# A graph kernel in three stages: one edge lot moved from the propagation to the adjacency stage, first norm and order flags relocated, four accumulator banks

**Profile.** How to read it: one execution, slowest core, us unless ns; L and a number is a source line. 1 busy time by engine, 2 the same in 40 slices (tenths; PEclk the granted TensorE clock), 3 DMA queues, 4 the chain that set the end, 5 groups by cost and what they waited for, 6 DMA issues and landing times. The chain is left out here.

```text
span 3601.0 us, 105324 instructions
## 1 busy us (share of the span) xinstructions
PE 2535.1 (70%) x35364; PEld 2213.0 (61%) x35364; DVE 2736.7 (76%) x5976; ACT 1352.9 (38%) x4059; POOL 2418.8 (67%) x2008
## 2 busy tenths in 40 slices
PE   1576655666656529989989899895577777787772
PEld 0354444444444418888888888884577777676772
DVE  6877777777777736666666766666899998999997
ACT  1544333334434311111111111111566666666662
POOL 3188888778888755777777777777355555555552
PEclk9965555555555559999999999997788888988885
DMA  8444333443452229999999999994666666666662
GB/s 288 173 162 160 152 123 153 161 161 142 159 148 83 99 112 377 396 365 397 395 364 395 381 401 395 380 395 180 229 232 216 237 221 223 235 229 230 224 235 65
DMA packets 228302, 870.94 MB, mean 242 GB/s; under 512 B 89443, under 2 KB 148707, under 8 KB 183074
## 3 DMA queue, kind: packets, MB, share of 16 engines
q1 hardware_dynamic: 167130, 728.90, 53.6%
q10 hardware_dynamic: 9768, 96.89, 6.8%
q0 software_dynamic: 51232, 42.56, 3.8%
HBM read 670.80 MB, written 197.52 MB: 241 GB/s over the span
## 5 line engine op out<-in xcount | busy, mean ns | idle before, releaser
L710 POOL DMA_INDIRECT slot_table<-w_pay,w_slot x1568 | 1824.5, 1164 | 605.1 <-issue 394.7
L1224 PE MATMUL pL<-p_parts,p_adj 128*128 128x144 bf16 x12250 | 817.1, 229 | 121.9 <-DVEq L1266 63.6
L1224 PEld LDWEIGHTS pL<-p_parts,p_adj 128*128 128x128 bf16 x12250 | 792.5, 99 | 143.2 <-issue 141.6
L1036 PE MATMUL pA<-ohk,ohb 128*128 128x98 bf16 x3200 | 343.1, 276 | 389.8 <-DVE ohk L999 312.8
L1600 ACT ACTIVATE h_all<-c_rows,c_ac 128x48 f32<-128x48 f32 x2401 | 561.1, 323 | 79.7 <-DVE c_ac L1569 79.7
L1036 PEld LDWEIGHTS pA<-ohk,ohb 128*128 128x128 bf16 x3200 | 259.9, 134 | 507.0 <-issue 357.6
L1476 POOL TENSOR_TENSOR c_msg<-c_msg 128x637 f32<-128x637 f32 x196 | 233.1, 1189 | 440.6 <-DVE c_msg L1538 440.6
L1072 ACT ACTIVATE adj<-pA 128x392 bf16<-128x392 f32 x800 | 353.0, 493 | 395.9 <-PE pA L1036 390.6
L797 ACT ACTIVATE w_hid<-w_pH,b1c 96x512 f32<-96x512 f32 x196 | 133.9, 683 | 785.2 <-PE w_pH L745 785.2
L1675 PE MATMUL cG<-c_tabp,c_ohT 128*128 128x81 bf16 x7056 | 374.4, 223 | 4.8 <-DVE c_msg L1538 2.6
L1675 PEld LDWEIGHTS cG<-c_tabp,c_ohT 128*128 128x128 bf16 x7056 | 350.5, 113 | 6.4 <-DVE c_msg L1538 3.1
(11 more groups left out here) (277 smaller groups left out, 3142.1 us busy)
## 6 DMA issues: line engine op xcount, KB each, us to landing
p_adj<-adj_table SPq DMA_DIRECT2D x250, 1568.0 KB
c_lanes<-lane_table SPq DMA_DIRECT2D x150, 768.0 KB, 6.6
adj_table<-adj ACTq DMA_DIRECT2D x50, 1568.0 KB
c_rows<-slot_table SPq DMA_DIRECT2D x255, 255.0 KB, 4.1
slot_table<-zero SPq DMA_DIRECT2D x42, 1249.5 KB
c_lanes<-lane_table SPq DMA_DIRECT2D x50, 832.0 KB
w_attr<-in_edge_attr_dram SPq DMA_DIRECT2D x49, 640.0 KB
slot_table<-w_pay,w_slot POOLq DMA_INDIRECT x1568
```

Source lines behind the costliest of these rows:

```text
L710: pool.indirect_dma_start(slotT, bass.IndirectOffsetOnAxis(ap=slot[:, t:t + 1], axis=0), pay[:, t, :], None, bounds_check=SLOTS - 1, oob_i ...
L1036: m = nc.tensor.matmul(pA[:, n % 2, j * KG:(j + 1) * KG], ohb[:, b % OB, g * (PT // 2) + j, :], ohk[:, b % OB, g * (PT // 2) + j, :])
L1224: x_ = nc.tensor.matmul(pL[:, half, o * H3:(o + 1) * H3], adj[:, q, n * P:(n + 1) * P], parts[:, n, :, :].rearrange("p t f -> p (t f)"), s ...
```

**Timings so far.**

| what | before |
|---|---|
| time, median of 3 (range) | 3607.06 us (3606.85 to 3611.03) |
| profiled execution: time, span | 3602.99 us, 3601.0 us |
| busy share of the span | PE 70%, DVE 76%, ACT 38%, POOL 67% |
| adjacency stage, VectorE's first one-hot; first scatter; last scatter starts | 118.83; 162.74; 1324.64 us |
| propagation, first scatter; VectorE's last update; last scatter starts | 1377.34; 2483.34; 2516.12 us |
| first norm on VectorE, in the propagation's program | 2488.92 to 2503.40 us |
| order flags on VectorE | 2522.06 to 2523.47 us |
| convolution's first DMA; first `c_ohT`; last `n_agg` | 2524.80; 2547.51; 3541.65 us |
| final norms, output stored from | 3543.22; 3586.58 us |

**Reference program.**

```python
w = dinv[row] * dinv[col]                    # self loops included
def step(h, _):                              # K = 5 steps, ALPHA = 0.8
    m = segment_sum(w[:, None] * h[row], col)
    return (1 - ALPHA) * m + ALPHA * x, None
h, _ = lax.scan(step, x, None, length=5)
x = layernorm(x + h)                         # the first norm

gate = silu(edge_attr @ W1.T + b1) @ W2.T + b2 + sum(ei * (ej @ adaptW.T))
msg  = gate * x[dst] * (cw * node_mult[dst])[:, None]
agg  = segment_sum(msg, src) / clip(segment_sum(node_mult[dst], src), 1e-8)
x = layernorm(x + layernorm_affine(x + agg))
```

**Patch.** The adjacency stage takes 25 lots, all over two strips each, and the propagation 24; its last pair of turns has no lot. GpSimd now waits for the preceding chunk's landing, and gives its buffer back, ahead of the fourth scatter of a chunk and no longer behind the eighth. The bank `pR` is dropped: its labels and offsets lie in the free columns of `pG`, and in the adjacency stage the first gates of a lot wait until the offsets have been read; `pA` has four banks in place of two. The residual and the first norm move into the convolution's program, ahead of the node tables and behind the first block's row loads and `take_ends`; the order flags run behind the last norm, beside the output's store. In the convolution's loop `take_ends` stands ahead of `sources`. The scalar, tensor and sync programs follow the same loops.

```diff
-        PROP = 25
+        PROP = 24
         W0 = NWIN - PROP
-        DOUBLE = ND // 2 - W0
...
-            pR = ps("w_pR", [P, 512], c=c)
+            GATES = CT // 2 * 2 * H
+            assert GATES + P <= 512 and GATES + NB <= 512
+            offs = pG[:, 0, GATES:GATES + NB]
+            labs = pG[:, 1, GATES:GATES + P]
...
                     for t in range(a, b):
+                        if t == a + 3:
+                            v = (q - 1) % MC
+                            n = 16 * (chunks[v][1] - chunks[v][0])
+                            pool.wait_ge(s_sc[v], w * n + n)
+                            pool.sem_inc(s_free, 1)
                         if before_each:
                             before_each(t)
                         pool.indirect_dma_start(slotT, bass.IndirectOffsetOnAxis(ap=slot[:, t:t + 1], axis=0), pay[:, t, :], None,
                                                 bounds_check=SLOTS - 1, oob_is_err=False).then_inc(s_sc[q], 16)
-
-                    v = (q - 1) % MC
-                    n = 16 * (chunks[v][1] - chunks[v][0])
-                    pool.wait_ge(s_sc[v], w * n + n)
-                    pool.sem_inc(s_free, 1)
...
+            def gates(pe, w, q, offsets_first):
                 pe.wait_ge(s_hid, w * MC + q + 2)
 
                 pe.wait_ge(s_pay, w * MC + q + 1)
                 pe.sem_inc(s_pe, 1)
+                if q == 0 and offsets_first:
+                    pe.wait_ge(s_offb, w + 1)
...
-                pA = ps("pA", [P, 2, 512], c=c)
+                BANKS = 4
+                pA = ps("pA", [P, BANKS, 512], c=c)
...
-                        with pool.Fori(0, DOUBLE) as w:
+                        with pool.Fori(0, W0) as w:
                             pool.wait_ge(s_clear, w + 1)
 
-                            def in_step(t):
-
-                                pool.wait_ge(s_turn, w * (2 * MARKS) + (18 + t * (2 * MARKS - 8) // WT))
-                                pool.sem_inc(s_poolgo, 1)
-                            win.scatter(pool, w, in_step)
-                        with pool.Fori(DOUBLE, W0) as w:
-                            pool.wait_ge(s_clear, w + 1)
-
                             def in_single(t):
 
-                                pool.wait_ge(s_turn, w * MARKS + (DOUBLE * MARKS + 10 + t * MARKS // WT))
+                                pool.wait_ge(s_turn, w * MARKS + (10 + t * MARKS // WT))
                                 pool.sem_inc(s_poolgo, 1)
                             win.scatter(pool, w, in_single)
...
-                        with dve.Fori(0, DOUBLE) as w:
-                            for turn in range(2 * MARKS):
-                                one_hots(4 * w + turn // NBAT, turn % NBAT)
-                                if turn == 0:
-                                    win.fields(dve, w)
-                                if turn == 2:
-                                    win.counts(dve, w)
-                                if turn in (10, 12, 14):
-                                    win.ranks(dve, w, turn // 2 - 4)
-                                if turn >= 18 and turn % 4 == 2:
-                                    win.rows_out(dve, w, (turn - 18) // 4)
-                        with dve.Fori(DOUBLE, W0) as w:
+                        with dve.Fori(0, W0) as w:
                             for turn in range(MARKS):
-                                one_hots(2 * w + 2 * DOUBLE + turn // NBAT, turn % NBAT)
+                                one_hots(2 * w + turn // NBAT, turn % NBAT)
...
+                    half = NM // 2
+
+                    def turns(k, m2, w):
+                        for v in range(2):
+                            body(k * NM + 2 * m2 + v, (2 * m2 + v) * MD, v, w)
+
+                    with eng.Fori(0, STEPS - 1) as k:
                         if before:
                             before(k)
-                        with eng.Fori(0, NM // 2) as m2:
-                            for v in range(2):
-                                body(k * NM + 2 * m2 + v, (2 * m2 + v) * MD, v, k * (NM // 2) + m2 + W0)
+                        with eng.Fori(0, half) as m2:
+                            turns(k, m2, k * half + m2 + W0)
                         if after:
                             after(k)
+                    if before:
+                        before(STEPS - 1)
+                    with eng.Fori(0, half - 1) as m2:
+                        turns(STEPS - 1, m2, m2 + ((STEPS - 1) * half + W0))
+                    turns(STEPS - 1, half - 1, None)
...
-                        nc.vector.tensor_tensor(x_sb, x_sb, h_all[:, 0:NB, :], ALU.add)
-                        nc.vector.drain()
-                        ln0(dve)
-
-
-                with nc.Block() as block:
-                    rrow = sb("p_rrow", [1, 4], F32, c)
-                    s_tr = sem("p_tr")
-
-                    @block.tensor
-                    def _(pe):
-                        nc.tensor.transpose(win.pT[0:1, 0:P], win.rtop[:, :], ident[:, :]).then_inc(s_tr, 1)
-                        nc.tensor.transpose(win.pT[0:1, P:2 * P], win.dtop[:, :], ident[:, :]).then_inc(s_tr, 1)
-
-                    @block.vector
-                    def _(dve):
-                        dve.wait_ge(s_tr, 2)
-                        nc.vector.tensor_reduce(rrow[:, 0:1], win.pT[0:1, 0:P], AX, ALU.max)
-                        nc.vector.tensor_reduce(rrow[:, 2:3], win.pT[0:1, P:2 * P], AX, ALU.max)
...
-                        nc.vector.memset(gx[:, :, :, :], 1.0)
-                        dve.wait_ge(s_io, 2)
-                        nc.vector.tensor_copy(io_b[:, :], io_i[:, :])
-                        nc.vector.tensor_copy(idx[:, :], io_p[:, :])
-                        nc.vector.drain()
-                        nc.vector.tensor_copy(dst_h[:, :, H:W1c], mult[:, :].unsqueeze(2))
-                        nc.vector.tensor_tensor(dst_h[:, :, 0:H], x_sb, mult[:, :].unsqueeze(2).to_broadcast([P, NB, H]), ALU.mult)
-                        nc.vector.drain()
-                        split(dve, [tabp[:, :, t, 0:W1c] for t in range(3)], dst_h[:, :, :], dr)
-                        nc.vector.drain().then_inc(s_rdy, 1)
...
+                        nc.vector.tensor_tensor(x_sb, x_sb, h_all[:, 0:NB, :], ALU.add)
+                        dve.wait_ge(s_io, 2)
+                        nc.vector.tensor_copy(io_b[:, :], io_i[:, :])
+                        nc.vector.tensor_copy(idx[:, :], io_p[:, :])
+                        nc.vector.drain()
+                        nc.vector.memset(gx[:, :, :, :], 1.0)
+                        take_ends(0, 0, True, 0)
+                        ln0(dve)
+                        take_ends(1, 1, False, 0)
+                        nc.vector.tensor_copy(dst_h[:, :, H:W1c], mult[:, :].unsqueeze(2))
+                        nc.vector.tensor_tensor(dst_h[:, :, 0:H], x_sb, mult[:, :].unsqueeze(2).to_broadcast([P, NB, H]), ALU.mult)
+                        nc.vector.drain()
+                        split(dve, [tabp[:, :, t, 0:W1c] for t in range(3)], dst_h[:, :, :], dr)
+                        nc.vector.drain().then_inc(s_rdy, 1)
...
-                        take_ends(0, 0, True, 0)
-                        take_ends(1, 1, False, 0)
-                        nc.vector.drain()
...
+                            if c_ == NCK - 2 and not last:
+                                take_ends(S + 2, (u + 2) % UN, False, it + (u + 2) // UN)
                             sources(it, k, i)
                             dve.wait_ge(s_ad, i + 1)
                             nc.vector.tensor_tensor(ac[:, k % 2, 0:n], ad[:, k % 2, 0:n], rows[:, u, CUT[c_]:CUT[c_ + 1], H], ALU.mult).then_inc(s_ac, 1)
                             if started(it, k, 1):
                                 messages(it, (k - 1) % (UN * NCK), i - 1)
-                            if c_ == NCK - 2 and not last:
-                                take_ends(S + 2, (u + 2) % UN, False, it + (u + 2) // UN)
...
                         copy_lanes(0, True)
+                        ln0_s(act)
                         copy_lanes(1, False)
+                        act.wait_ge(s_rdy, 2)
...
+        def order_flags(c):
+
+            row = sb("o_row", [1, 4], F32, c)
+            pT = ps("o_pT", [P, 512], c=c)
+            s_tr = sem("o_tr")
+
+            def beside(block, c_):
+                @block.tensor
+                def _(pe):
+                    nc.tensor.transpose(pT[0:1, 0:P], rtop[:, :], ident[:, :]).then_inc(s_tr, 1)
+                    nc.tensor.transpose(pT[0:1, P:2 * P], dtop[:, :], ident[:, :]).then_inc(s_tr, 1)
+
+            def behind(dve):
+                dve.wait_ge(s_tr, 2)
+                nc.vector.tensor_reduce(row[:, 0:1], pT[0:1, 0:P], AX, ALU.max)
+                nc.vector.tensor_reduce(row[:, 2:3], pT[0:1, P:2 * P], AX, ALU.max)
...
+                    beside, behind = order_flags(t)
+                    final_block(agg, v[:, :, :], h_all[:, 0:NB, :], tmp[:, :, :], beside=beside, behind=behind)
```

(103 more changed lines are left out.)

15 lines of the change are left out of this document (1 added, 14 removed).

**After the run.** The edit cost 5.4% of the run time.

| | before | after |
|---|---|---|
| median (range), 8 runs each | 3606.95 us (3602.41 to 3613.72) | 3806.45 us (3794.82 to 3814.03) |
| ratio, 95% interval | | 1.0544 (1.0528 to 1.0561) |
| span of the profiled execution | 3601.0 us | 3800.5 us |

A forecast was written before the change was run, and what follows sets the result against it. The prediction took GpSimd's scatters to set the pace in the adjacency stage. Its terms summed to +14 us without new waits, plus +15 us for the landing waits: 3635 us, range 3588 to 3685.

The forecast's parts named there:

- I put +15 us on them: Both stages: GpSimd waits for the preceding chunk's landing one scatter earlier; likeliest cost of these new waits +15 us.
- its chances: Whole kernel: chances of 0.20 faster, 0.12 the same and 0.68 slower.
- Stalls of up to 1 us a chunk can't be absorbed for ever: Propagation: GpSimd's 45 us a lot equals the pair of turns; in the adjacency stage each stall adds in full.
- One more lot beside the adjacency: Adjacency stage: a 25th lot of scatters adds +48.5 us; its first scatter comes about seven turns earlier, -8 us.
- The propagation, whose last pair of turns lost its lot: Propagation: turns stay the same in number; the lot leaving the last pair gives back about 3 us of shared DMA time.
- The passage from the last update to the convolution's first one-hot: Tail before the convolution: no scatter left there, 64 us shrinks to about 41 us in series, so -23 us.
- forecast sum of +14: Whole kernel, without new waits: +48.5 - 8 - 3 - 23 = +14 us.
- The way to a faster kernel: Convolution: VectorE's waits shrink by 1 us or more in each of 49 blocks, landing waits cost nothing: about 3575 us.
- put nothing on the convolution: Convolution: PE's next group waits for VectorE's sums right behind `take_ends` in any case; nothing expected from its new place.
- The return of the buffer: Adjacency stage: earlier return of buffers relieves engines that don't bind there, so it was given nothing.

**Why the direction was right and the size wrong.**

**The main cause.** GpSimd's wait for the landing of the preceding chunk, moved ahead of the fourth scatter, costs 190 of the 200 us. With only that edit the kernel before took 3803.61 us instead of 3613.32; with the wait put back, everything else of the change kept, the kernel took 3614.11 us. In the kernel before, GpSimd's scatters and the usual 0.3 us gaps between them fill both stages (48.5 us a lot beside the adjacency; 45.4 in the propagation, where a pair of turns takes about as long), so a wait in its queue has no slack to go into. In 19 of the 25 lots of the adjacency stage and in 78 of the 96 chunks of the propagation a landing takes longer than the three scatters, 3.8 us, that the change leaves for it. The time follows the place of the wait: 3806, 3699, 3625 and 3614 us with it ahead of the fourth, the fifth, the sixth scatter and behind the eighth, all else as changed.

**The failed step: "I put +15 us on them".** The prediction named the mechanism: the trace before shows a landing ahead of the fifth scatter of a chunk, and the change waits for it one scatter earlier. By its chances slower was the likeliest. But it priced these waits at 15 us where they cost 192 (3806.45 as changed, 3614.11 with the wait put back; 190 where the kernel before got the wait alone). Three things were wrong in that term:
- It took the landing's delay from one scatter of the propagation, named at the fifth scatter of a chunk, and carried it over to the adjacency stage, where the mean DMA share is only 0.38. There the trace before already showed later landings; in 5 of the 24 lots the profile names one ahead of the sixth scatter of the last chunk, as here:

```profile
502.33 0.98 POOL L710 DMA_INDIRECT slot_table<-w_pay,w_slot  x1 [0.30 <-DMA slot_table<-w_pay,w_slot]
```

  That is two scatters, 2.6 us, behind the fourth. Measured with the change: 3.0 to 4.1 us in 19 of 25 lots, 2.3 us a lot on average beyond the usual 0.3; the stage took 1262.7 us instead of 1207.1 with the wait put back, 56 us more.
- "Stalls of up to 1 us a chunk can't be absorbed for ever" was right, but the sum then charged almost none of them. A row that shows GpSimd's pace equal to that of the stage (1.41 us a scatter, 45 us a lot) allows no absorption: four stalls of up to 1 us in each of 24 lots would have made up to 96 us. Measured were 6.0 us a lot: against the kernel with the wait put back, the propagation up to VectorE's last update took 114 us more, and the passage to the convolution 14 us more.
- Up to 1 us a chunk was too little as well: measured were 1.5 us on average. Of each stall the last 0.8 us lie behind the landing, as VectorE's start on the returned buffer shows, and only 0.3 us of them are the usual gap. Some 0.5 us in each of 97 stalls make about 50 of the 190 us; that is an estimate from the traces, and no run tests it.

**The other terms, read from the kernel with the wait put back.** One more lot beside the adjacency: the last scatter of that stage ends 37.5 us later (1363.1 against 1325.6), forecast +48.5 - 8 = +40.5. The propagation, whose last pair of turns lost its lot: 5 us less (1152.7 against 1158.0), forecast -3. The passage from the last update to the convolution's first one-hot: 63.9 us before, 39.3 with the wait put back, -24.6 against -23 forecast. With the wait as changed only -10 of it is seen, since GpSimd, behind by the stalls, ends its last scatter 7 us after the last update. These terms and the convolution's +7.5 (next paragraph) add up to +15 us, near the forecast sum of +14 and equal to the difference of the two profiled executions. Side by side, however, the medians are 3614.11 and 3613.32 us, +0.8: the kernel before was profiled in one of its shorter executions (3602.99 us) and the other in its longest (3618.12). So 14 of these 15 us are a spread between executions and chips, and which of the terms holds it stays open.

**The way to a faster kernel did not come.** The prediction named as the strongest way to the other side that VectorE's waits in the convolution shrink by 1 us a block, to about 3575 us, and its own sum put nothing on the convolution. Measured, the convolution is 7.5 us longer from its first one-hot to its last sum (1001.6 us against 994.1), in the kernel after and with the wait put back alike, while with only the wait moved its loop kept its length (956.7 us from the first sum to the last, 956.9 before, 963.9 after). `take_ends` ahead of `sources` is the only edit in that loop and so the likely reason; it wasn't run by itself, so this is not shown.

**The return of the buffer brings nothing.** With the wait behind the eighth scatter VectorE waited 124.7 us in 720 for a buffer, and 163.1 us with the earlier return. It waits for GpSimd's pace, and the wait that comes with the earlier return slows GpSimd.

**What to carry to other kernels.**

A wait in the queue of the engine that sets the pace is paid in full; before moving one up, find in the old trace when the awaited event happens, for each place and stage by itself, and charge the difference times the number of waits, with the time that the engine takes to start again (here 0.8 us). An engine whose mean instruction plus the usual gap already fills the stage's period has no slack, whatever its busy share (here 77 and 79%) says. And a buffer handed back earlier helps only if the one who waits for it is not waiting for that same engine's pace.

**What the hardware showed that I had not expected.**

- The landing of an indirect scatter of 128 rows depends on what else the DMA engines carry. In the kernel after it came no later than VectorE's start on the buffer returned for it, where VectorE was waiting. From the end of the chunk's last scatter to that start it was about 1.4 us in the quiet parts of the adjacency stage, 5.3 us in the median in the propagation (DMA share 0.90), and 6.4 to 7.5 us while two zero stores of 1249.5 KB, an adjacency store of 1568 KB and an attribute load of 640 KB were under way. A quiet case:

```profile
208.42 0.98 POOL L718 DMA_INDIRECT slot_table<-w_pay,w_slot  x1 [0.30 <-issue]
...
210.77 0.18 DVE L904 COPY w_pay<-w_meta 128x24 f32<-128x24 f32 x1 [6.08 <-POOLq L715]
```

- Issuing the zero stores in four more lots brought the stall of 3.2 to 4.1 us to just those four; the adjacency stores and attribute loads alone had not brought it. The Trainium skill, page "DMA: Bandwidth & Descriptors", section "Queues, rings and completion order", says that each DMA engine takes turns between its queues, a whole packet at a time. The runs agree in so far as a landing comes later while large transfers are under way; none of them shows the order of single packets.
- None of that is in the scatter's own time, which stayed at 0.98 us in the median in all kernels. The Trainium skill, page "Perfetto Trace Analysis", section "DMA Instruction — SWDGE (GPSIMD)", says that the profiler's end of such an instruction is the end of making descriptors, not of moving the data; the trace agrees, with 0.98 us for the instruction and 1.4 to 7.5 us from its end to the landing, as read above.
- A wait that is met late costs more than the lateness: GpSimd's next scatter started 0.8 us behind the release that VectorE shows, where the gap between two scatters is otherwise 0.3 us.
